# A quantised feed-forward layer: h loaded by ScalarE's queue, W2's blocks by SyncE's alone, W2's remainders made on VectorE

**Trace summary.** The page is one execution under the profiler, slowest core; times in us unless marked ns, Lnnn a source line. Parts: engine busy times, 40 slices in busy tenths (PEclk is TensorE's granted clock), DMA queues, the critical chain, the costliest instruction groups (busy, mean ns, idle before and its releaser), DMA issues. The chain is left out here.

```text
span 1596.6 us, 19963 instructions
## 1 busy us (share of the span) xinstructions
PE 1426.9 (89%) x6873; PEld 703.2 (44%) x6873; DVE 1048.2 (66%) x1654; ACT 513.4 (32%) x860; POOL 897.6 (56%) x778
## 2 busy tenths in 40 slices
PE   9999889898999998999989988894667699999998
PEld 8888734343433343444333433341222244444343
DVE  6887787978878776888878887763223285023535
ACT  5787523333423332322222222212121122323221
POOL 2577656665565753455555555534434366666765
PEclk9999999999999999999999999997777899999999
DMA  6579965868669685878777878763343532344774
GB/s 195 152 201 219 215 152 143 188 152 188 151 168 158 143 142 132 177 186 184 173 144 183 173 176 177 173 189 96 109 148 107 185 132 93 106 145 150 288 277 168
DMA packets 344002, 264.86 MB, mean 166 GB/s; under 512 B 277890, under 2 KB 290910, under 8 KB 343902
## 3 DMA queue, kind: packets, MB, share of 16 engines
q1 hardware_dynamic: 323358, 206.69, 51.3%
q10 hardware_dynamic: 20544, 56.90, 14.3%
HBM read 174.40 MB, written 46.14 MB: 138 GB/s over the span
## 5 line engine op out<-in xcount | busy, mean ns | idle before, releaser
L703 POOL TENSOR_TENSOR w<-wf,w 128x512 f16<-128x512 f32 x302 | 385.0, 1299 | 274.9 <-ACT w L894 274.9
L894 ACT ACTIVATE w<-wf 128x512 f16<-128x512 f32 (+2 forms) x174 | 162.1, 942 | 526.8 <-PE bank L1125 353.6
L1233 PE MATMUL bank<-xT_a 128*128 128x512 f16 x616 | 243.3, 395 | 86.6 <-POOL xT_a L733 76.0
L1123 PE MATMUL bank<-hbuf,w 128*128 128x512 f16 x604 | 236.2, 391 | 40.5 <-DVE tmp L1475 32.9
L1123 PE MATMUL bank<-xT_a,w 128*128 128x512 f16 x604 | 232.2, 384 | 27.7 <-ACT tmp L926 16.4
L1234 PE MATMUL bank<-xT_a 128*128 128x512 f16 x616 | 243.4, 395 | 0.0
L1235 PE MATMUL bank<-xT_a 128*128 128x512 f16 x616 | 242.6, 394 | 0.0
L1124 PE MATMUL bank<-hbuf,w 128*128 128x512 f16 x604 | 235.4, 390 | 0.0
L1125 PE MATMUL bank<-hbuf,w 128*128 128x512 f16 x604 | 234.9, 389 | 0.0
L1124 PE MATMUL bank<-xT_a,w 128*128 128x512 f16 x604 | 232.1, 384 | 0.0
L1125 PE MATMUL bank<-xT_a,w 128*128 128x512 f16 x604 | 231.8, 384 | 0.0
(11 more groups left out here) (142 smaller groups left out, 1930.0 us busy)
## 6 DMA issues: line engine op xcount, KB each, us to landing
hbuf<-h_a SPq DMA_DIRECT2D x55, 512.0 KB, 5.2
raw<-in_L_ffn_w_dram SPq DMA_DIRECT2D x84, 256.0 KB, 3.6
sc<-s1T ACTq DMA_DIRECT2D x84, 256.0 KB, 4.5
sc<-s3T ACTq DMA_DIRECT2D x84, 256.0 KB, 4.3
hbuf<-h_t SPq DMA_DIRECT2D x33, 512.0 KB, 4.4
h_a<-hbuf SPq DMA_DIRECT2D x22, 512.0 KB, 4.2
sc<-s2T ACTq DMA_DIRECT2D x44, 256.0 KB, 4.0
h_b<-hbuf SPq DMA_DIRECT2D x22, 512.0 KB, 5.2
```

Source lines behind the costliest of these rows:

```text
L703: last = nc.gpsimd.tensor_tensor(w[:, j, 1, :], wf_part(part)[:, j], w[:, j, 0, :], ALU.subtract)
L894: nc.scalar.activation(w_part(n, part)[:, :, 0, :], wf_part(part), ACT.Copy).then_inc(s_hi[part], 1)
L1123: nc.tensor.matmul(dst, w_hi, x_hi, start=start, stop=False, skip_group_check=more)
L1233: nc.tensor.matmul(dst, h[:, 0, tok], w[:, 0, :], start=j == 0 and not more, stop=False, skip_group_check=more)
```

**Starting point.**

| | us |
|---|---|
| median of 3 executions (lowest, highest) | 1603.4 (1597.0, 1607.08) |
| profiled execution | 1598.52 |
| its span in the profile | 1596.6 |
| TensorE busy | 1426.9 (89%) |
| VectorE busy | 1048.2 (66%) |
| GpSimd busy | 897.6 (56%) |
| ScalarE busy | 513.4 (32%) |

**Computes.**

```python
def dequant_q40(w, s, out_features, in_features):
    msb = w >> 4
    lsb = (w & 15 ^ 8) - 8
    g = jnp.concatenate([msb, lsb], axis=1).reshape(-1, GROUP)
    deq = g.astype(s.dtype) * s[:, None]
    return deq.reshape(out_features, in_features)
...
dim = x.shape[-1]                              # 1024
hidden = w1.shape[0] * w1.shape[1] * 2 // dim  # 2752
W1 = dequant_q40(w1, s1, hidden, dim)
W3 = dequant_q40(w3, s3, hidden, dim)
W2 = dequant_q40(w2, s2, dim, hidden)
a = jnp.einsum('bsd,hd->bsh', x, W1)
b = jnp.einsum('bsd,hd->bsh', x, W3)
h = jax.nn.silu(a) * b
return jnp.einsum('bsh,dh->bsd', h, W2)
...
x = x + _L0_xattn_ref(_layernorm(x, axis=-1), ctx_4096, ctx_4096, ...)
x = x + _L0_ffn_ref(_layernorm(x, axis=-1), ...)
```

**Modification.**

1. The down part's loads of h (`load_t`) are issued by ScalarE's queue, two items ahead of `t_high`; SyncE's queue keeps, for the blocks that are made in the down part, their scales (`load_sc`), their turns and the loads of their packed words, in a loop of its own that isn't ordered with the items. The last two stores of h, and the loads and stores of the sums, come behind that loop.
2. `w2_low` moves from GpSimd to VectorE, one item ahead; in the items VectorE unpacks the next block before it scales the present one.
3. From the second half of the up part on, unpacked words have two places (`nats`), so an unpacking waits for the turn before last and not for the last one.
4. In the up part, h is stored and its differences are formed one step earlier in the programs. The statistics of the second half's x are taken one batch per step, the pairs are begun every five steps, and the four parts of a pair are split and turned in two steps.

The body of `load_t` is the same on either engine but for the engine's name, and so is that of `w2_low`.

```diff
@@ -170,6 +170,7 @@
         t16 = left[:, 0:4 * L].rearrange("p (n h s) -> p n h s", n=2, h=2)
         w2T = left[:, 4 * L:4 * L + 4 * HALF].rearrange("p (n h c) -> p n h c", n=2, h=2)
         s2_sum = wf[:, 0:2, :]
+        nats = [nat[:, :], rest[:, 14 * HALF:15 * HALF].bitcast(i16)]
         w13_f = w13[:, :, :, :].rearrange("p n h c -> p (n h c)").bitcast(fp32)
@@ -358,6 +359,16 @@
                 else:
                     eng.wait_ge(s_item, q + 1 - (q + 1) // DUOS)
 
+
+        TWO_NATS = place_of[blocks_of(NT)[0]]
+
+        def nat_of(g):
+            return nats[g % 2 if g >= TWO_NATS else 0]
+
+        def nat_held(g):
+
+            return g - 2 if g > TWO_NATS else g - 1
+
         def raw_rows(name):
 
             return raw[:, place_of[name] % 2].rearrange("p m r j -> p (m r j)").rearrange("p (c j) -> p c j", c=K)[:, :, 0:G]
@@ -384,11 +395,12 @@
             return quads[d][:, t, j, :]
 
 
-        PAIR_AT = (0, 4, 9, 13)
+
+        PAIR_AT = (0, 5, 10, 15)
 
         def x_work(n):
 
-            return [(NP + r, n - at) for r, at in enumerate(PAIR_AT) if 0 <= n - at <= 6 and n < NT]
+            return [(NP + r, n - at) for r, at in enumerate(PAIR_AT) if 0 <= n - at <= 5 and n < NT]
 
 
         PART_OF = {SECOND: (0, 0), THIRD: (1, 0), SEVENTH: (1, 1), FOURTH: (0, 1)}
@@ -466,7 +478,7 @@
                 if g >= 2:
                     sp.wait_ge(s_w, g - 1)
                 dst = turned[:, g % 2].rearrange("p (c h) -> p c h", h=P)
-                sp.dma_start(dst, nat[:, :], transpose=True).then_inc(w_turned[g % 2], 16)
+                sp.dma_start(dst, nat_of(g), transpose=True).then_inc(w_turned[g % 2], 16)
                 load_raw(g + 2)
 
             def h_stored(tile):
@@ -497,30 +509,16 @@
-            def load_t(q):
...
-                    sp.dma_start(t_other[:, m % 2, :], h_a[2 * j] if s == SEVENTH else h_t2[j]).then_inc(other_in[m % 2], 16)
+            def load_sc(name):
+
+                g, i, d = place_of[name], 2 * (name % DUOS), name // DUOS
+                sp.wait_ge(s_w, g - 1)
+                for e in range(2):
+                    rows = s2T[d * ROWG:(d + 1) * ROWG]
+                    k = 2 * i + e
+                    src = rows[k:min(k + 3, ROWG):2 if k + 2 < ROWG else 1]
+                    src = src.unsqueeze(0).to_broadcast([G] + list(src.shape))
+                    sp.dma_start(sc[e * G:(e + 1) * G, g % 2, :].rearrange("p (t h) -> p t h", t=2), src).then_inc(sc_in[g % 2], 16)
 
...
-                if n == NS - 1:
-                    for q in range(2):
-                        load_t(q)
-                if n >= 2:
-                    store_h(n - 2)
-                if n > NT and n % 2:
+                if 1 <= n < NS - 1:
+                    store_h(n - 1)
+                if n >= NT and n % 2 == 0:
                     load_first((n - NT) // 2)
-                for p, at in reversed(x_work(n)):
+                for p, at in x_work(n):
+                    if at in (4, 5):
+                        for part in ("ab", "cd")[at - 4]:
+                            turn_x(p, part)
+                for p, at in x_work(n):
                     if at == 0:
                         load_pair(p)
-                    if 3 <= at <= 6:
-                        turn_x(p, "abcd"[at - 3])
 
...
             for n in range(NS):
                 load_tiles(n)
-            for q in range(ITEMS):
-                s, j = divmod(q, DUOS)
-                if q >= 2:
-                    load_t(q)
-                if q % 2 == 0 and DUOS + 1 + q // 2 < 2 * DUOS:
-                    turn_w(DUOS + 1 + q // 2)
-                if q == 8:
-                    store_h(NS - 2)
-                    store_h(NS - 1)
+            for name in range(DUOS + 1, 2 * DUOS):
+                load_sc(name)
+                turn_w(name)
+            store_h(NS - 2)
+            store_h(NS - 1)
+            for s in PART_OF:
                 for u in range(UNITS):
-                    if j == 4 and s - 1 in PART_OF:
-                        store(s - 1, u)
+                    load_acc(s, u)
                 for u in range(UNITS):
-                    if j == 6 and s in PART_OF:
-                        load_acc(s, u)
-            for u in range(UNITS):
-                store(FOURTH, u)
+                    store(s, u)
             for u in range(UNITS):
                 sp.wait_ge(out_done[u], 64)
 
...
-            def w2_low(q):
-                pool.wait_ge(s_hi["2"], q + 1)
-                w = w2T[:, q % 2]
-                nc.gpsimd.tensor_tensor(w[:, 1, :], w2_source(q), w[:, 0, :], ALU.subtract).then_inc(s_lo["2"], 1)
-
...
             def step(n):
+                for p, at in x_work(n):
+                    if at == 3:
+                        rstd_2(2 * p)
+                        rstd_2(2 * p + 1)
                 if n > 0:
                     w_low(n, "y0")
-                if n >= 2:
-                    h_sums(n - 2)
-                for p, at in x_work(n):
-                    if at == 2:
-                        rstd_2(2 * p)
-                        rstd_2(2 * p + 1)
                 if n + 1 < NS:
                     w_low(n + 1, "x")
+                for p, at in x_work(n):
+                    if at in (4, 5):
+                        for part in ("ab", "cd")[at - 4]:
+                            x_low(p, part)
+                if n + 1 < NS:
                     w_low(n + 1, "y1")
                 if n + 1 < NS and not is_end(n + 1):
                     w_low(n + 1, "z")
                 for p, at in x_work(n):
                     if at == 3:
                         combine_x(p)
-                    if 3 <= at <= 6:
-                        x_low(p, "abcd"[at - 3])
+                if 1 <= n < NS - 1:
+                    h_sums(n - 1)
...
             for q in range(ITEMS):
-                w2_low(q)
                 t_low(q)
...
+            def h_stored(tile):
+                act.wait_ge(h_out[tile % 2], 16 * (tile // 2 + 1))
+
+            def load_t(q):
+                s, j = divmod(q, DUOS)
+                if q == 0:
+                    for part in X_PARTS:
+                        act.wait_ge(x_turned[part], 16 * PAIRS)
+                after(act, s_lo["t"], q - 2)
+                if s in (SIXTH, SEVENTH):
+                    act.wait_ge(t2_out, 16 * (j + 1))
+                    src = h_t2[j]
+                elif s in (FIRST, SECOND, FOURTH):
+                    tile = 2 * j + (s != FIRST)
+                    h_stored(tile)
+                    src = h_a[tile]
+                else:
+                    tile = 2 * j + (s == THIRD)
+                    h_stored(NT + tile)
+                    src = h_b[tile]
+                act.dma_start(t_raw[:, q % 3, :], src).then_inc(t_in[q % 3], 16)
+                if s in (SEVENTH, FOURTH):
+                    m = q - SEVENTH * DUOS
+                    if m < 2:
+                        h_stored(NS - 2 + m)
+                    after(act, s_tsub, m - 1)
+                    act.dma_start(t_other[:, m % 2, :], h_a[2 * j] if s == SEVENTH else h_t2[j]).then_inc(other_in[m % 2], 16)
+
...
                 load_sc(names[0])
+                for p, at in x_work(n):
+                    if at == 3:
+                        norm_2(2 * p)
+                        norm_2(2 * p + 1)
+                    if at in (4, 5):
+                        for part in ("ab", "cd")[at - 4]:
+                            x_high(p, part)
+                if n == NS - 1:
+                    for q in range(2):
+                        load_t(q)
                 if n + 1 < NS:
...
-                for p, at in x_work(n):
-                    if at == 2:
-                        norm_2(2 * p)
-                        norm_2(2 * p + 1)
                 if n + 1 < NS and not is_end(n + 1):
                     w_high(n + 1, "z")
-                for p, at in x_work(n):
-                    if 3 <= at <= 6:
-                        x_high(p, "abcd"[at - 3])
...
             for q in range(ITEMS):
+                if q + 2 < ITEMS:
+                    load_t(q + 2)
                 t_high(q)
                 w2_high(q)
-                if q >= 2 and q % 2 == 0 and DUOS + q // 2 < 2 * DUOS:
-                    load_sc(DUOS + q // 2)
...
             def unpack(g):
                 name = stream[g]
                 dve.wait_ge(raw_in[g % 2], loads[g])
-                if g > 0:
-                    dve.wait_ge(w_turned[(g - 1) % 2], 16 * ((g - 1) // 2 + 1))
+                nat, held = nat_of(g), nat_held(g)
+                if g in (TWO_NATS, TWO_NATS + 1):
+                    dve.wait_ge(x_turned["b"], 16 * PAIRS)
+                if held >= 0:
+                    dve.wait_ge(w_turned[held % 2], 16 * (held // 2 + 1))
...
+
+            def w2_low(q):
+                dve.wait_ge(s_hi["2"], q + 1)
+                w = w2T[:, q % 2]
+                nc.vector.tensor_tensor(w[:, 1, :], w2_source(q), w[:, 0, :], ALU.subtract).then_inc(s_lo["2"], 1)
 
...
```

(12 more changed lines are left out.)

**After the run.** New time over old: 0.948, so faster.

The changed kernel takes 1521.2 us (median of 4, from 1512.2 to 1538.2) against 1600.8 for the kernel before beside it: a ratio of 0.948, interval 0.939 to 0.957. So it is 80 us faster; 1498 was forecast, with a range of 1468 to 1535. The four times are 1512.2, 1512.8, 1529.7 and 1538.2 us; the last counts as a slow run and is left out of the ratio. The execution that was profiled took 1512.2 us.

The account below looks back on a forecast made before the run. The prediction took a ring through loads of h and scales, scaling, unpacking and turns to hold the down part's first 22 items, TensorE needing 11 us per two items. Sum: 1603 - 81 - 12 - 12 = 1498 us, between 1468 and 1535.

Parts of the forecast that it names:

- a ring per two items: Down part's first 22 items: chain of W2's blocks, 19.4 us per two items; breaking it gives 81 us less.
- unpacking ahead of scaling, into a second place: Down part's first 22 items: VectorE unpacks before scaling, helping break the ring; included in the 81 us.
- The 55 later items: Down part from SIXTH on: GpSimd loses a subtraction of about 1.2 us on split, remainder, matmul; 12 us less.
- The way to the other side: VectorE holds items from SIXTH on, loads of h late: 7.5 us each, 110 us cost, 1620 us; slower 0.01.
- The second half of the up part: Additions on VectorE stand behind unpackings that waited for turns; a second place gives back 12 us.
- the 32.9 us that it started from: Up part's second half: TensorE's wait for VectorE's additions, of which a third was to come back.
- The step from VectorE's wait for turns to TensorE's time: Up part's second half: a second place for unpacked words shortens TensorE's wait for VectorE's additions by a third, 12 us.
- the regrouped statistics I count as nothing: Regrouping of the statistics was given no effect in the sum.

**Why the prediction was nearly right, and where it was wrong.**

The kernel went from 1600.8 to 1521.2 us (ratio 0.948, 0.939 to 0.957); forecast was 1498 us, between 1468 and 1535.

**The main cause of the gain was named, and its size met.** The prediction said that in the first 22 items of the down part a ring per two items (turn, load of h, load of scales, scaling, unpacking) held TensorE, and that 81 us would go when the turns no longer stood behind the loads of h on one queue, nor the scales behind ScalarE's splits. Those items went from 205.2 to 124.5 us, 80.7 less. The kernel before with only the queues separated took 131.5 us for them and 1551.3 in all, against 1601.3 for the kernel before beside it: the queues are the main cause. With the load of h also issued behind ScalarE's two splits, and nothing else changed, those items took 124.5 us and the kernel 1521.1: all of the 81 us. Of the 80.7 us about 22 are TensorE's clock, granted at 0.81 in the gappy stretch and 0.96 after; the rest are the gaps. The load of h and the load of scales changed queues together in every kernel that was run, so what each move gave by itself isn't shown.

**A part of the reason was wrong.** The prediction also had unpacking ahead of scaling, into a second place, as part of what breaks the ring. With one place and the old order put back into the changed kernel, those items took 125.4 us. VectorE's scaling and unpacking are 5.1 us of a round of 19.4 us; the loads taken out of the round were enough.

**The 55 later items: 12 us forecast, 9 measured, but out of two larger terms that were not seen.** That the sum came near is luck. The prediction had GpSimd lose 1.2 us on the path from split to matmul, and took the load's move to ScalarE as free. It isn't. With the queues alone these items took 333.9 us against 307.1: the load for two items ahead waits for GpSimd to be done with the buffer, and the splits stand behind it, so ScalarE and GpSimd go round in 5.49 us without TensorE. Putting the load behind the splits gave 23 us back (310.8). The move of W2's remainders to VectorE takes 1.15 us out of the same ring, and is worth 38 us there in the changed kernel: with them back on GpSimd the 55 items took 336.2 us and not 297.9. Without that ring its worth may be about what was forecast: the kernel with the load behind the splits and the remainders on GpSimd took 310.8 us there, the changed kernel 297.9, 13 us less; but these two differ in the load's place too. The way to the other side that the prediction named had late loads in it, but blamed VectorE's sums; the slow form of this stretch came from ScalarE waiting ahead of its splits.

**The second half of the up part: 12 us forecast, 25 measured, for another reason.** The prediction gave it to the second place for unpacked words. With one place it takes 438.4 us, with two 436.8, and before 461.5 (and a third of the 32.9 us that it started from is 11, not 12). The step from VectorE's wait for turns to TensorE's time didn't hold. What remains is the earlier storing, loading and differencing of h: GpSimd's wait of 97.9 us for the load of the earlier tile, with the weights' remainders behind it, is gone, and TensorE's idle time in that half went from 49.4 to 31.0 us. This is by exclusion, no kernel had that part alone; and the two kernels with only the queues changed took 453.7 and 463.0 us for that half, so the size is known to some 10 us.

**The step that failed: "the regrouped statistics I count as nothing".** The first half went from 435.0 to 463.3 us. It isn't the statistics, whose regrouping stayed in the kernel that won it back, but what was regrouped with them: the splits of two parts of x are put ahead of the weights' split, the copy of p1 and the silu on ScalarE, one step after the turns whose places they fill were issued. ScalarE waited 44.4 us for those turns, in 8 waits; TensorE was idle for 48.0 us of that half where it had been for 28.7, and busy for 9 us more at a clock of 0.96 and not 0.98. With x's splits moved back behind the weights' and all else of the change kept, the first half took 433.2 us and the kernel 1487.2; with the old handling of the pairs altogether, 1485.2. The runs of the changed kernel lie further apart (1512 to 1530 us) than those of the two kernels without the early splits (1481 to 1489 and 1485 to 1488); but a kernel that never had them, with the queues separated and the load behind the splits, spread from 1516 to 1531, so this isn't shown to come from them.

**The sum came near partly by luck.** In the profiled executions the gain is 86 us where 105 were forecast: 28 lost in the first half that weren't in the sum, 13 more won in the second half than forecast, and 3 fewer in the 55 items. So the two largest errors, each over 10 us, had opposite signs. Without the term called nothing the kernel takes 1485 to 1487 us, 11 to 13 under the forecast.

**What to carry to other kernels.**

Ask of each transfer not which queue is free but what will stand behind its wait: the same load cost at most 4 us behind the splits and 27 ahead of them, because it waited for a buffer that another engine frees late. Work that waits for a DMA belongs behind the work that another engine waits for, even when it is ready most of the time. When a change has several parts, price each by its own place in the order of every engine; the part that was called nothing here cost 28 us, beside a gain of 80.

**What was not expected of the hardware.**

- The same kind of turn of x in the up part's first half landed after 9.8 us (median) in the changed kernel, after 5.4 with the second half's x worked on as before, and after 4.8 with only the splits of x moved behind the weights' splits, though the bytes are the same. In one step of the changed kernel, loads of scales were issued at 503.6 us, between two turns at 502.4 and 506.4, and the issue of the two turns held SyncE's queue for 13.6 us. The Trainium skill (DMA: Bandwidth & Descriptors, Issuing engines are not separate DMA queues) says that DMAs of different issuing engines run on the same 16 engines and interleave; that fits, but no run here took the loads of scales away, so why the turns landed late stays open.
- In the down part the load of h landed after 4.5 us from ScalarE's queue and 4.8 from SyncE's before (median, tensor h_a), after 4.5 and 4.4 us from the tensor h_t, and after 3.3 and 3.3 from h_b. The move itself made the transfer neither slower nor much faster.
- A remainder of W2 of 128x512 takes 1.20 us on VectorE (mean of the 44 of the commonest kind, from 0.68 to 1.65) and 1.15 on GpSimd: the move bought no speed, only another place in the order.
